# A two-layer decoder on one core: rows stored in two parts, the second stage's first steps reordered, two output banks in cross attention, the causal mask added by TensorE, six residual tiles

**Profile.** How to read it: one execution, slowest core, us unless ns; L and a number is a source line. 1 busy time by engine, 2 the same in 40 slices (tenths; PEclk the granted TensorE clock), 3 DMA queues, 4 the chain that set the end, 5 groups by cost and what they waited for, 6 DMA issues and landing times. The chain is left out here.

```text
span 3076.8 us, 48615 instructions
## 1 busy us (share of the span) xinstructions
PE 2767.8 (90%) x16114; PEld 2474.5 (80%) x16114; DVE 2054.7 (67%) x4047; ACT 1675.5 (54%) x4244; POOL 1762.0 (57%) x2193
## 2 busy tenths in 40 slices
PE   8599999968999999986799789999999996879998
PEld 7488887857888888875799688888898885769998
DVE  5377777756878888886256466767677777774334
ACT  2155555536888888863455355655656553543222
POOL 0177777734766666663245278788888786540000
PEclk9699999988999999998899899999999998889999
DMA  5635555444332333231411321211211111532101
GB/s 205 198 103 160 152 156 159 152 149 146 120 114 94 111 115 115 85 122 54 127 50 56 112 84 64 79 55 56 78 64 60 57 41 58 181 124 88 33 27 33
DMA packets 215272, 310.81 MB, mean 101 GB/s; under 512 B 47190, under 2 KB 112770, under 8 KB 212914
## 3 DMA queue, kind: packets, MB, share of 16 engines
q1 hardware_dynamic: 215026, 307.70, 31.4%
HBM read 211.27 MB, written 96.37 MB: 100 GB/s over the span
## 5 line engine op out<-in xcount | busy, mean ns | idle before, releaser
L744 POOL TENSOR_TENSOR mh_quant_d<-mh_quant_a,mh_quant_d 128x512 f32<-128x512 f32 x208 | 277.4, 1334 | 17.4
L819 ACT ACTIVATE mh_quant_d<-mh_quant_d 128x512 f32<-128x512 f32 x256 | 159.8, 624 | 109.1 <-POOL mh_quant_d L744 108.8
L738 POOL TENSOR_SCALAR mh_quant_d<-mh_quant_a 128x512 f32<-128x512 f32 x208 | 132.8, 638 | 135.2 <-DVE mh_quant_err L722 89.4
L722 DVE TENSOR_REDUCE mh_quant_err<-mh_quant_d 128x8 f32<-128x512 f32 x256 | 173.4, 678 | 37.8 <-ACT mh_quant_d L819 36.1
L1580 PE MATMUL bank<-ga_eT,ga_v 128*128 128x400 f32 (+1 forms) x384 | 169.8, 524 | 30.3 <-DVE ga_zl L1766 30.2
L2277 POOL TENSOR_TENSOR fq_var<-fq_mv,eps_ln 100x1 f32<-100x1 f32 x16 | 3.7, 229 | 314.7 <-DVE fq_mv L2220 314.7
L1537 PE MATMUL bank<-ga_xt,ga_wqh 128*128 128x400 f32 x512 | 177.3, 409 | 1.6 <-DVE ga_xt L164 1.6
L1730 ACT ACTIVATE ga_e<-ga_e,ga_nm 100x361 f32<-100x361 f32 x256 | 152.8, 597 | 38.2 <-DVE ga_nm L1825 36.7
L777 POOL TENSOR_TENSOR ga_quant_d<-ga_quant_a,ga_quant_near 128x512 f32<-128x512 f32 x128 | 165.1, 1290 | 13.4 <-DVE ga_quant_err L722 2.9
L1726 ACT ACTIVATE ga_e<-ga_e,ga_rs 100x361 f32<-100x361 f32 x256 | 152.6, 596 | 18.2 <-DVE ga_rs L1807 18.2
L1853 POOL TENSOR_TENSOR ga_qrs<-ga_qms,minus_half 100x4 f32<-100x4 f32 x64 | 68.0, 1063 | 163.5 <-DVE ga_qms L1760 163.5
(11 more groups left out here) (435 smaller groups left out, 10495.7 us busy)
## 6 DMA issues: line engine op xcount, KB each, us to landing
keys_turned<-kv_kt SPq DMA_DIRECT2D x16, 1448.0 KB, 5.8
ga_kt<-keys_turned SPq DMA_DIRECT2D x64, 362.0 KB, 2.9
ga_xt<-x_turned SPq DMA_DIRECT2D x48, 400.0 KB, 4.9
mh_xt<-x_turned SPq DMA_DIRECT2D x48, 400.0 KB, 4.8
qkv<-m_rows SPq DMA_DIRECT2D x16, 1000.0 KB
kv_rows<-qkv SPq DMA_DIRECT2D x50, 320.0 KB, 3.3
raw<-x SPq DMA_DIRECT2D x64, 200.0 KB
kv_ctx<-in_ctx SPq DMA_DIRECT2D x32, 256.0 KB, 5.2
```

The lines of the kernel that those rows point to most:

```text
L722: nc.vector.tensor_reduce(self.of(self.err, i)[:, s, :], self.error(i, s), AX, ALU.add).then_inc(self.summed.sem, 1)
L738: nc.gpsimd.tensor_scalar(e, a[:], 1.0 / SHRINKS[s], MAGIC, ALU.mult, ALU.add).then_inc(made.sem, 1)
L744: nc.gpsimd.tensor_tensor(e, a[:], e, ALU.subtract).then_inc(self.diff.sem, 1)
L819: nc.scalar.activation(self.error(i, s), self.error(i, s), ACT.Square).then_inc(self.squared.sem, 1)
```

**Starting point.**

| what | value |
|---|---|
| median of 3 executions | 3069.43 us (3067.51 to 3078.8) |
| the profiled execution | 3078.59 us, of which the span shown 3076.8 us |
| PE / PEld / DVE / ACT / POOL busy | 2767.8 / 2474.5 / 2054.7 / 1675.5 / 1762.0 us |
| share of the span | 90 / 80 / 67 / 54 / 57% |
| mean granted clock of TensorE | 0.949 |
| stages in the trace (us) | m 0 to 116, kv 116 to 671, ga 671 to 1441, first ffn to 1717, mh 1717 to 2620, memory to 2748, second ffn to the end |

**Task.**

```python
q, k, v = ...                        # 16 heads, each 32 + 16 rotary values
scores = einsum('bsid,bsjd->bsij', q, k) * SCALER        # block 1: over the HEADS of one token
out = einsum('bsij,bsjd->bsid', softmax(scores), v) @ Wo + bo
# block 2: cross attention, 16 query heads of 128, 4 key heads, rms-normed q and k, keys/values from the context
# block 3: sign weights, relu, 512 -> 2048 -> 512
scores = einsum('biph,biqh->biqp', k, q)                 # block 4: causal attention, 16 heads of 128
masked = scores * mask - 1e10 * (1.0 - mask)
attn = softmax(masked / sqrt(128)); out = W_O @ (attn @ v)
# block 5: attention to the context itself under a mask, no weights
# block 6: w_fc and w_proj quantised in blocks of 64 (16 trial scales, least error kept), relu squared
```

**Patch.** Five edits, each in one phase.

1. `mla_project`: a batch's rows are stored by two DMAs, partitions 0 to 95 and partitions 96 to 99.
2. `kv_and_attend`: the keys' and values' weights become two units, and their high and low parts move from before step 0 into steps 0 and 1; the gain moves to step 1 on VectorE, ScalarE's wait for `made` to step 3; VectorE's wait for the quantiser's table into step 0. SP's order becomes: two row sets, table and first quantiser tile, a context, small loads, a context, three row sets, two contexts, x, second quantiser tile.
3. `cross_attention`: for m from 10 to 52 the odd ones attend into `tail_bank`, the even ones into `z_bank`; the wait is for the last m in the same bank.
4. `mha`: TensorE writes the mask into the score bank (identity x mask, one matmul of 400 columns, F32R) before the scores, which are added to it; the query is scaled by 1/sqrt(128) when it is copied; VectorE takes the negative maximum from PSUM in one instruction; ScalarE reads the scores from PSUM. Score n waits for the exponentials of n-1. Two copies on VectorE make identity and mask once.
5. `mha`: six residual tiles in place of four, and the last quantised tile is stored after the rows of batches 8 and 9.

```diff
@@ mla_project
-        rows_out = [Signal(f"{ph}_rows_out{n}", B // RR, 16) for n in range(RR)]
+        rows_out = [Signal(f"{ph}_rows_out{n}", B // RR, 32) for n in range(RR)]
-                sp.dma_start(qkv.rearrange("(b t) d -> b t d", t=S)[b_, :, :], rows[b_ % RR][:].rearrange("p h d -> p (h d)"))\
+                to, r = qkv.rearrange("(b t) (h d) -> b t h d", t=S, h=H)[b_, :, :, :], rows[b_ % RR]
+                sp.dma_start(to[0:96, :, :].rearrange("t h d -> t (h d)"), r[0:96, :, :].rearrange("p h d -> p (h d)"))\
                     .then_inc(rows_out[b_ % RR].sem, 16)
+                sp.dma_start(to[96:S, :, :], r[96:S, :, :]).then_inc(rows_out[b_ % RR].sem, 16)
@@ kv_and_attend, SP
-            for n in range(LR):
+            load_rows(0)
+            load_rows(1)
+            qz.start_sp()
+            load_ctx(0)
+            small_load()
+            load_ctx(1)
+            for n in range(2, LR):
                 load_rows(n)
-            small_load()
-            for s in range(4):
-                load_ctx(s)
+            load_ctx(2)
+            load_ctx(3)
             for b_ in range(XR):
                 load_x(b_)
-            qz.start_sp()
             qz.load(1)
@@ kv_and_attend, ACT
-            w["hi"]()
-            act.wait_ge(made.sem, made.upto(8))
+                if s == SH:
+                    act.wait_ge(made.sem, made.upto(8))
...
+                if s < 2:
+                    (w_key, w_value)[s]["hi"]()
@@ kv_and_attend, DVE
-            w["lo"]()
-            small_wait(dve)
-            nc.vector.scalar_tensor_tensor(out=gain[:], ...
-            dve.wait_ge(made.sem, made.upto(8))
             copy_q(0)
-            qz.start_dve()
...
+                if s == 0:
+                    qz.start_dve()
                 quant(2 * s)
...
+                if s < 2:
+                    (w_key, w_value)[s]["lo"]()
+                if s == 1:
+                    small_wait(dve)
+                    nc.vector.scalar_tensor_tensor(out=gain[:], ...
+                    dve.wait_ge(made.sem, made.upto(8))
                 quant(2 * s + 1)
@@ cross_attention
+        two_banks = range(2 * G + 2, NQ - 2 * G - 3)
+        def out_bank(m):
+            return tail_bank if m in two_banks and m % 2 else z_bank
+        def bank_before(m):
+            return max([k for k in range(m) if out_bank(k) is out_bank(m)], default=-1)
-                    since(pe, z_lo, m - 1)
+                    since(pe, z_lo, bank_before(m))
-                last = nc.tensor.matmul(z_bank[:, 0:N], v[m % 3][0:kk, c, :], ...
+                last = nc.tensor.matmul(out_bank(m)[:, 0:N], v[m % 3][0:kk, c, :], ...
@@ mha, PE
-                since(pe, masked, n - 1)
+                since(pe, exped, n - 1)
+                if n == 0:
+                    pe.wait_ge(mask_made.sem, mask_made.upto(0))
+                nc.tensor.matmul(score_bank[0:S, 0:N], same[:], mask[:].rearrange("p j k -> p (j k)"), start=True, stop=False,
+                                 skip_group_check=True)
                 for j in range(G):
-                                            start=True, stop=True, skip_group_check=True)
+                                            start=False, stop=j == G - 1, skip_group_check=True)
@@ mha, ACT
-                        last = nc.scalar.activation(E[n % 2][:, j, :], E[n % 2][:, j, :], ACT.Exp, bias=nm[n % 2][:, j:j + 1],
-                                                    scale=scale, accum_out=sm[n % 2][:, j:j + 1])
+                        last = nc.scalar.activation(E[n % 2][:, j, :], score_bank[0:S, cols(j)], ACT.Exp, bias=nm[n % 2][:, j:j + 1],
+                                                    accum_out=sm[n % 2][:, j:j + 1])
@@ mha, DVE
-                    nc.vector.tensor_tensor(E[b_][:], score_bank[0:S, 0:N].rearrange("p (j k) -> p j k", j=G),
-                                            small["causal"][:].unsqueeze(1).broadcast_to([S, G, S]), ALU.add).then_inc(masked.sem, 1)
-                    nc.vector.tensor_reduce(mx[b_][:], E[b_][:], AX, ALU.max).then_inc(maxed.sem, 1)
-                    nc.vector.tensor_scalar(nm[b_][:], mx[b_][:], -scale, None, ALU.mult).then_inc(negated.sem, 1)
+                    nc.vector.tensor_reduce(nm[b_][:], score_bank[0:S, 0:N].rearrange("p (j k) -> p j k", j=G), AX, ALU.max,
+                                            negate=True).then_inc(maxed.sem, 1)
@@ mha, SP and tiles
-        RES = 4
+        RES = 6
-            qz.store(NC - 1)
             for e in range(first_row - 4, 4 * BG):
                 store_rows(e)
+                if e == first_row - 3:
+                    qz.store(NC - 1)
                 if e + RES - 1 < 4 * BG:
                     sp.wait_ge(out_in[(e - 1) % RES].sem, out_in[(e - 1) % RES].upto((e - 1) // RES))
                     load_res(e + RES - 1)
```

More of the change, by code:

```diff
@@ L1604, in turn_back @@
                 since(pe, added, e - 1)
+                since(pe, z_lo, two_banks[-1])
                 for f in range(KC):
@@ L2310, in mha @@
         small, small_load, small_wait = small_loads(ph, ctx, [("causal", [S, S], F32, t["causal"])])
+        mask = sb(f"{ph}_mask", [S, G, S], F32R, ctx)
+        same = sb(f"{ph}_same", [S, S], F32R, ctx)
         xt = [sb(f"{ph}_xt{n}", [P, KC, 2, N], F32R, ctx) for n in range(2)]
@@ L2378, in mha @@
         projected, copied_out = (Signal(f"{ph}_{c}", len(items)) for c in ("projected", "copied_out"))
-        scored, masked, maxed, negated, exped, recip, scaled, turned, copied = (
-            head(c) for c in ("scored", "masked", "maxed", "negated", "exped", "recip", "scaled", "turned", "copied"))
+        scored, maxed, exped, recip, scaled, turned, copied = (
+            head(c) for c in ("scored", "maxed", "exped", "recip", "scaled", "turned", "copied"))
+        mask_made = Signal(f"{ph}_mask_made", 1)
         attended, z_hi, z_lo = (head(c) for c in ("attended", "z_hi", "z_lo"))
@@ L2819, in do_dve @@
                 k += 1
+            nc.vector.tensor_copy(same[:], ident[0:S, 0:S])
+            nc.vector.tensor_copy(mask[:], small["causal"][:].unsqueeze(1).broadcast_to([S, G, S])).then_inc(mask_made.sem, 1)
             qz.start_dve()
@@ L3236, in shape_tables @@
             "shrinks": np.array([SHRINKS, [s * s for s in SHRINKS]], np.float32),
-            "causal": np.triu(np.full((S, S), -1e10, np.float32), 1)}
+            "causal": np.triu(np.full((S, S), -1e10 / np.sqrt(HD), np.float32), 1)}
 def kernel(**inputs):
```

47 lines of the change are left out of this document (26 added, 21 removed).

**Effect.** Faster: a run takes 1.1% less time than it did.

The changed kernel takes 3041.93 us (median of 4 runs, 3037.24 to 3046.01), the kernel before beside it on the same chip 3072.73 (3067.51 to 3078.8): ratio 0.9887, 95% interval 0.9871 to 0.9903. That is 30.8 us, where I had forecast 29.5. The profiled execution took 3046.01 us (span 3044.2), 32.6 less than that of before. The total was right; of its five terms two were near, one of them for a reason that I had not given.

What follows compares the result with a forecast made beforehand. Bounds: a hole between the first two stages, TensorE's pace and waits in cross and causal attention, and VectorE's residual-row waits. Terms -7 - 8.5 - 10 + 4 - 8 = -29.5 us from the 3069.4 median gave 3040 us, range 3015 to 3060.

Steps and rivals of the forecast that it cites:

- The likeliest course: Whole kernel: the five parts of the change together save 29.5 us, giving 3040 us; chance 0.48.
- rows' store: End of stage one: rows stored as 96 and 4 partitions end the stores earlier, gain 7 us (bounds 6 to 9).
- first steps, to the first maximum: Start of stage two: without waits for gain and weights, the first maximum moves from +19.3 to +8.4, 10.9 us.
- weights inside steps 0 and 1: Stage two: weight parts made inside these steps cost 1.2 us a step, 2.4 in all, leaving a net gain of 8.5.
- two banks: Cross attention: 18.4 us of TensorE's waits for the previous low part go; gain 10 us, bounds 0 and 18.4.
- mask: Causal attention: TensorE adding the mask costs 11.5 us and returns 7.5, net loss 4 (bounds: gain 3, loss 23).
- residual tiles, store of the last tile: End of causal attention: six residual tiles remove DMA waits before row additions; gain 8 us, bounds 4.2 and 8.
- with sixteen engines on 96 rows I take 314 / 0.90 = 349 GB/s: End of stage one: rate assumed for the remaining 5.17 MB, taking 14.8 us and ending at 107.8.
- The rival by which the store does nothing: End of stage one: HBM is full or the split transfer doesn't spread; 3047 us, chance 0.09.
- between 0 and 14; I take 7.5: Causal attention: us regained from TensorE's 17.3 us of waits for `mh_acc` once VectorE's reciprocal comes about 0.9 us earlier.
- The clock's rival: Causal attention: new 2.55 us waits bring low clock, 5.6 us each; 3090 with nine steps, 3152 with twenty; chance 0.06.
- moving the store of the last tile behind two row stores costs nothing: End of causal attention: the later store of the last quantised tile is priced at nothing, those rows being normalised before it.

Runs made afterwards that it cites:

- early weights: The changed kernel with the loads of the next stage's two weights issued four batches earlier; 3034.24 us, ratio 0.9865 to the kernel before.
- mask_undone: The changed kernel with the causal mask added by VectorE again, the rest of the change kept; 3044.50 us, ratio 0.993 to the kernel before.

**Why the prediction was right, and where it was not.**

The likeliest course came true in total, and by compensation, which is luck: what the store and the banks gave less, the mask and the low clock gave more.

| term | forecast | by the two traces | by removing it |
|---|---|---|---|
| rows' store | -7 | -1.8, -2.9 | -3.3, -4.1 to -4.8 |
| first steps, to the first maximum | -10.9 | -10.8 | not removed |
| weights inside steps 0 and 1 | +2.4 | +3.4 | not removed; +2.1 with early weights |
| two banks | -10 | -4.8 | -3.1 to the mean, -4.5 to -5.5 at full clock |
| mask | +4 | -13.4 | -4.2 |
| residual tiles, store of the last tile | -8 | -8.1 in its stretch, -5.5 with what stands before it | -3.9 for the tiles |

For the store the first figure of each pair is the MEMSET's place (113.75 against 115.57 and 117.07), the second the time from the last `m_rows` to it (12.76 or 12.06 against 15.66 and 16.85).

*Store.* The step that failed is "with sixteen engines on 96 rows I take 314 / 0.90 = 349 GB/s" for all of what is left. From 93 to 113.6 us the changed kernel moved 5.62 MB (the windows above, with 65 GB/s in the last 3.6 us) at 273 GB/s on average. The rate that I took was passed, but only behind 104 us (421 and 419); before, it was 242 to 268, stores and loads alike. What was left was more as well, 5.6 to 5.7 MB and not 5.17, since older stores were still under way. Both bounds, 6 and 9, were too high. The rival by which the store does nothing was half right: where stores go out as they are issued, the pace of each engine falls from 23.6 to 19.6 GB/s with the split, which takes back half of the six engines' gain; where they had queued it does not fall (26 to 27 in both), and 419 against 268 GB/s is nearly the 1.6 of the engines. The Trainium skill ("DMA: Bandwidth & Descriptors", section on why a DMA increments its semaphore by 16) had given 4.7 us by its count of engines; shares of 1.00 where stores run alone, against 0.59 to 0.63, agree with 96 partitions using sixteen. Its estimate came nearer than my 7. The other half of the miss is the order: I counted the 2 MB of weights as bytes to be moved before the end, and did not ask why they had to stand ahead of the last two stores. Moving one line gives 7 us more.

*First steps.* The count from the stage's start (+4.5 for the copies, +8.4 for the maximum) held to 0.1 us. It is read in the timelines and wasn't tried by putting the old order back. The steps with the parts inside take 1.7 us more each and not 1.2 (1.0 with early weights).

*Two banks.* The mechanism and the bounds held; "I take 10" was too much. Of 21.7 us of waits 14.5 are left, since 11.2 new ones appeared at `ga_ql`, `ga_acc` and `ga_eT`: 7.2 us are gone, of which some 5 arrive.

*Mask.* The failed step is "between 0 and 14; I take 7.5" for what VectorE's time gives back. It gives 12.4 (for 1.13 us a step put back, where the change took 1.04), and the matmul costs 9.2 where I had 11.5. The sign of the net was wrong, -3 to -4 and not +4, at the edge of my bounds or beyond it (gain 3, loss 23). I had credited the waits for `mh_acc` alone; the pieces' wait, which I had ruled out ("do not shrink"), fell by 2.7 us as well. Most of the 13.4 us in the first two traces is neither: 8.5 to 12.4 us lie between the kernel before and `mask_undone`, in part low clock. The clock's rival had its price too high: "costs half of them" is 0.4 us of busy time and 0.2 of the stage for each microsecond. The wait of score n for the exponentials of n-1 does not show in TensorE's list, as argued.

*Tail.* The 8 us are there, from the last low part to row 15 (16.49 against 8.40), with rows 1.98 us apart as counted; that half of them belong, by SP's waits, to the moved store, which I had priced at nothing, was luck of the sum. The failed step is "moving the store of the last tile behind two row stores costs nothing" as the whole of its price: it gained 4.2 us. Of the 8.1, 2.5 are lost ahead of that stretch: the maximum, my mark, now stands 0.4 us further ahead of the output sum that follows it (0.48 against 0.08), and VectorE waits 3.17 us for ScalarE's high part where it waited 1.33.

*The median.* I subtracted terms read in a profile 9 us slower than the median from the median. The kernel before gave medians of 3075.39, 3070.58 and 3081.95 us on three chips, so the slower profile was as typical as the median; the granted clock moves with it (0.954 at 3064.8, 0.947 at 3081.95).

**What to carry to other kernels.**

Ask of each transfer in front of a stage's last store whether anything needs it so early or so late: two weights issued ahead of the last two stores hid 7 us of a better store. Before a window's rate is called that of loads or of stores, look at the packet sizes in it; and look at more than one window, since the same stores went at 314 and at 419 GB/s on sixteen busy engines. When an edit moves work from one engine to another, price both directions by themselves (double the one, put the other back): the net of 3 to 4 us was the difference of 9 and 12, and two traces alone had shown 13. Compare single profiles of a stage only at the same granted clock: the two banks were 3.1 us against a mean and 4.5 to 5.5 against profiles at full clock.

**What the runs showed of the hardware.**

With stores alone, sixteen engines (96 partitions and 4) moved 419 GB/s at a share of 1.00 and ten engines (100 partitions) 268 at 0.63, 26 to 27 GB/s for each busy engine. In other windows with stores alone the same packets went slower, on sixteen engines (314 GB/s at 1.00, 260 at 0.83) more so than on ten (223 at 0.59), also with every other engine idle; the cause is not shown. Loads alone, rows of 2048 bytes, went at 242 GB/s at 0.88 (101 to 104 us of the changed kernel). Nine profiles of the same causal stage took 805.1 to 811.3 us with 20 to 48 us at the lower clock, and TensorE's busy time followed its granted clock. A second mask matmul of 400 columns cost 0.14 us a step where the starts of such neighbours are 0.18 us apart. The Trainium skill ("DMA: Bandwidth & Descriptors", section "Measured") gives 425 GB/s for a load of 16 MB issued from GpSimd; no run here has such a load, and the nearest rate is the 419 of the stores.
